# A fused attention and mixture-of-experts block on one core: memory matrices read in place, zeros in eleven pieces, rows evicted a step later, weights scaled on GpSimd

## What was changed

Four edits. (1) PE reads the memory matrices of pairs 0 to 3 in MEMO itself; only pairs 4 to 15 still go through MR, in a list of copies written straight out instead of a loop. (2) The zeros are written in eleven DMAs of up to 8 slots, one behind each of the MR copies of pairs 4 to 14, with a semaphore for each group; the wait for them moves on POOL from ahead of all scatters to ahead of each group's. (3) ACT's eviction of the rows of pair p - 2 moves from the end of step p into step p + 1, behind that step's logarithm and exponential. (4) ACT's sixteen scalings go; POOL makes the product itself, with the scale as an operand broadcast over 512 columns, ahead of its rounding and subtraction, and waits for each of its own three instructions.

```diff
@@ steps @@
             for p in range(PAIRS - 2, PAIRS + 2):
                 step(p, p % 2, p // 2)
+            last()
             route(GROUPS - 1)
@@ sync @@
-            sp.wait_ge(zero_ready, 1)
-            for g in range(GROUPS):
-                sp.dma_start(xg[g].rearrange("(t p) d -> p t d", p=128),
-                             zero[:].rearrange("p (o d) -> p o d", o=1).broadcast_to([128, ST[g] * SH, 2 * D])).then_inc(zeroed, 16)
...
-            sp.wait_ge(w_ready, 1)
-            for j in range(2):
-                memory(0, j)
-            with sp.Fori(1, PAIRS // 2) as n:
-                for j in range(2):
-                    memory(n, j)
+            sp.wait_ge(zero_ready, 1)
+            for p in range(LOOPED, PAIRS):
+                sp.wait_ge(fold_ready, p - EARLY + 1)
+                if p > LOOPED + 1:
+                    sp.wait_ge(mem_done, p - 1)
+                sp.dma_start(MR[:, p % 2, :], MEMO[:, p, :]).then_inc(mr_in[p % 2], 16)
+                clear(p - LOOPED)
@@ gpsimd @@
+            pool.wait_ge(ws_ready, 1)
             for c in range(2 * E):
-                parts = WST[:, c // E, c % E * FF:(c % E + 1) * FF].bitcast(f16)
+                w = WST[:, c // E, c % E * FF:(c % E + 1) * FF]
+                parts = w.bitcast(f16)
                 wt = WT[:, c % 2 * FF:(c % 2 + 1) * FF]
+                nc.gpsimd.tensor_tensor(wt, w, f_scales[:, c // E:c // E + 1].broadcast_to([128, FF]),
+                                        ALU.mult).then_inc(ws_scaled, 1)
                 pool.wait_ge(ws_scaled, c + 1)
                 nc.gpsimd.tensor_copy(parts[:, 0:FF], wt).then_inc(ws_high, 1)
                 pool.wait_ge(ws_high, c + 1)
                 nc.gpsimd.tensor_tensor(parts[:, FF:2 * FF], wt, parts[:, 0:FF], ALU.subtract).then_inc(ws_ready, 1)
+                pool.wait_ge(ws_ready, c + 2)
-            pool.wait_ge(zeroed, 16 * GROUPS)
             def scatter(g):
+                pool.wait_ge(zeroed[g], 16 * (ZERO0[g + 1] - ZERO0[g]))
@@ scalar @@
+            def rows(s):
+                ge(act, parts_turned, s + 1)
+                nc.scalar.activation(ROW[:, ds(s * PT * 2 * D, PT * 2 * D)], psH[:].bitcast(f16), ACT.Copy).then_inc(row_ready, 1)
...
                     nc.scalar.activation(rstd2[:, 2, :], rstd2[:, 1, :], ACT.Exp, scale=-0.5).then_inc(ln2_exp, 1)
+                if has(p - 3):
+                    rows(p - 3)
...
-                if weights:
-                    scale_weights(half - 2, 2 * j)
...
-                if has(r):
-                    ge(act, parts_turned, r + 1)
-                    nc.scalar.activation(ROW[:, ds(r * PT * 2 * D, PT * 2 * D)], psH[:].bitcast(f16),
-                                         ACT.Copy).then_inc(row_ready, 1)
@@ tensor @@
-                    ge(pe, mr_in[j], 16 * (half + 1))
+                    held = MEMO[:, p, :] if isinstance(p, int) and p < LOOPED else MR[:, j, :]
+                    if not isinstance(p, int) or p >= LOOPED:
+                        pe.wait_ge(mr_in[j], 16 * (half - LOOPED // 2 + 1))
+                    elif p >= EARLY:
+                        pe.wait_ge(memo_ready, 2 * (p - EARLY + 1))
```

More of the change, by code:

```diff
@@ L45, in build_adaln_block @@
     EARLY = 2
+    LOOPED = 4
+    ZS = 8
+    ZERO0 = tuple(sum(-(-s // ZS) for s in ST[:g]) for g in range(GROUPS + 1))
     MIX0 = S0[1] // BODY + 3
@@ L173, in build_adaln_block @@
         ones_ready, const_ready, iota_done, route_const = sem("ones_ready"), sem("const_ready"), sem("iota_done"), sem("route_const")
-        zero_ready, zeroed = sem("zero_ready"), sem("zeroed")
+        zero_ready, zeroed = sem("zero_ready"), [sem(f"zeroed{g}") for g in range(GROUPS)]
         setup_link = sem("setup_link")
@@ L224, in links, with steps @@
             return link
-        def steps(eng, step, route, after={}, first_loop={}):
+        def steps(eng, step, route, after={}, last=lambda: None):
             for p in range(-1, 4):
@@ L231, in steps @@
                 after.get(p, lambda: None)()
-            for g, (first, last) in enumerate(((0, 2), (2, 5))):
-                with eng.Fori(first, last) as n:
+            for g, (first, end) in enumerate(((0, 2), (2, 5))):
+                with eng.Fori(first, end) as n:
                     for k in range(2):
-                        step(2 * n + 4 + k, k, n + 2, **(first_loop if g == 0 else {}))
+                        step(2 * n + 4 + k, k, n + 2)
                 route(g)
@@ L359, in ring, with clear @@
                         store(h, n - LAG // RING, k)
[L361 to L366, removed]
-            sp.wait_ge(w_ready, 1)
-            for j in range(2):
-                memory(0, j)
-            with sp.Fori(1, PAIRS // 2) as n:
-                for j in range(2):
-                    memory(n, j)
-            sp.wait_ge(ws_ready, 2 * E + 2)
+            def clear(n):
+                for g, a in enumerate(ZERO0[1:]):
+                    if ZERO0[g] <= n < a:
+                        s = (n - ZERO0[g]) * ZS
+                        rows = xg[g][s * SLOT:min(s + ZS, ST[g]) * SLOT, :].rearrange("(t p) d -> p t d", p=128)
+                        sp.dma_start(rows, zero[:].rearrange("p (o d) -> p o d", o=1).broadcast_to([128, rows.shape[1], 2 * D])
+                                     ).then_inc(zeroed[g], 16)
+            sp.wait_ge(zero_ready, 1)
[5 more added lines that the diff above has]
+                clear(p - LOOPED)
+            sp.wait_ge(ws_ready, 2 * E + 1)
             ring(0)
@@ L527, in _, with step @@
             first_norm(0)
-            def step(p, j, half, weights=False):
+            def step(p, j, half):
                 q, r = p - 1, p - 2
@@ L611, in _ @@
             steps(act, step, route, {0: lambda: first_norm(1), 1: lambda: first_norm(2), 3: lambda: act.wait_ge(ln1_ready, 3)},
-                  first_loop={"weights": True})
+                  last=lambda: rows(PAIRS - 1))
             def gelu(t, k, n, e):
@@ L1070, in step @@
                             last = mm(product(MEMORY, b, t), SIG[b * 64:b * 64 + DM, j, t * TOK:(t + 1) * TOK],
-                                      MR[b * 64:b * 64 + DM, j, :], start=True, stop=True)
+                                      held[b * 64:b * 64 + DM, :], start=True, stop=True)
                     last.then_inc(mem_done, 1)
```

8 lines of the change are left out of this document (3 added, 5 removed).

## The program it belongs to

```
h = layernorm(x) * (1 + ca) + sa
q, k, v = h Wq', h Wk', h Wv';  sq, sk = elu(q) + 1, elu(k) + 1
memory_output = (sq @ memory) / clip(sq @ memory_norm)
local_output  = causal linear attention of sq, sk, v, over its denominator
x = x + ga * ((g * memory_output + (1 - g) * local_output) Wo')
h = layernorm(x) * (1 + cb) + sb
cw = the two largest of softmax(h Wgate') over 8 experts, the rest 0
x = x + gb * sum over experts of cw[e] * (gelu(h W1[e] + b1[e]) W2[e] + b2[e])
```

## Baseline

| | |
|---|---|
| median of three runs | 908.89 us |
| the profiled execution: its own time, its span | 909.11 us, 907.3 us |
| busy: PE, DVE | 421.7 us (46%), 454.2 us (50%) |
| busy: POOL, ACT | 320.7 us (35%), 306.2 us (34%) |
| granted TensorE clock, mean | 0.734 of full speed |
| HBM traffic | 21.75 MB read, 34.90 MB written |

### Its profile

The page is one execution under the profiler, slowest core; times in us unless marked ns, Lnnn a source line. Parts: engine busy times, 40 slices in busy tenths (PEclk is TensorE's granted clock), DMA queues, the critical chain, the costliest instruction groups (busy, mean ns, idle before and its releaser), DMA issues.

```text
span 907.3 us, 14576 instructions
## 1 busy us (share of the span) xinstructions
PE 421.7 (46%) x4184; PEld 356.2 (39%) x4185; DVE 454.2 (50%) x1076; ACT 306.2 (34%) x658; POOL 320.7 (35%) x374
## 2 busy tenths in 40 slices
PE   4101443644104754015525999821499961697000
PEld 3100443633003743014304989710398850485000
DVE  6300784657004784005513888610389950585854
ACT  2200354662003853004303666500266630353000
POOL 3630003364771006760372000377200067312674
PEclk9999776775556876555666999955699985787655
DMA  3998000000110011113112333421133331231432
GB/s 108 333 328 229 4 7 3 4 6 23 52 52 18 6 29 42 52 46 94 38 51 58 100 94 93 98 64 52 46 94 91 87 96 52 72 88 47 140 92 64
DMA packets 127805, 69.22 MB, mean 76 GB/s; under 512 B 53408, under 2 KB 123168, under 8 KB 127520
## 3 DMA queue, kind: packets, MB, share of 16 engines
q1 hardware_dynamic: 119584, 52.09, 21.0%
q0 software_dynamic: 8192, 16.79, 6.4%
HBM read 21.75 MB, written 34.90 MB: 62 GB/s over the span
## 4 chain that ended last, share of the span: by engine, by line
PE 34%; issue 22%; DVE 12%; another core or an unknown queue 11%; SPq 6%; ACT 5%; POOL 5%; DMA 2%; ACTq 1%; DVEq 1%; POOLq 0%
PE psA L1105 15%; PE psA L1093 8%; SPq L329 4%; POOL ROW L481 3%; PE psV L1093 3%; PE psH L1093 3%; PE psH L1007 2%; SPq L320 2%; DVE ATT L722 2%; DMA MR<-MEMO 1%; ACT ROW L604 1%; DVE stats L665 1%; POOL WST L461 1%; DVE w_bound L891 1%
## 5 line engine op out<-in xcount | busy, mean ns | idle before, releaser
L481 POOL DMA_INDIRECT ROW<-slot_out,POS x128 | 136.2, 1064 | 274.5 <-DMA slot_out<-VP 182.6
L1105 PE MATMUL psA<-WST,ATT 128*128 x2040 | 152.5, 226 | 95.0 <-issue 92.2
L470 POOL DMA_INDIRECT slot_rows<-ROW,POS x128 | 124.4, 972 | 156.7 <-DVE EXPT L866 107.0
L1105 PEld LDWEIGHTS psA<-WST,ATT 128*128 128x128 f16 x2040 | 131.1, 101 | 112.5 <-issue 107.0
L924 DVE TENSOR_SCALAR ATT<-ATT,f_scales 128x1024 f16<-128x1024 f32 x85 | 63.9, 752 | 176.3 <-remote 87.2
L619 ACT ACTIVATE ATT<-psA,b1T,f_scales 128x256 f32<-128x256 f32 x172 | 83.0, 562 | 93.1 <-remote 52.3
L926 DVE SCALAR_TENSOR_TENSOR ATT<-ATT,f_scales 128x1024 f16<-128x1024 f32 x85 | 109.2, 1284 | 3.0
L619 ACT ACTIVATE ATT<-psV,b1T,f_scales 128x256 f32<-128x256 f32 x84 | 42.8, 560 | 133.0 <-remote 99.6
L1093 PE MATMUL psA<-WT,WST 128*128 128x256 f16 x516 | 73.2, 292 | 27.8 <-issue 20.2
L1093 PEld LDWEIGHTS psA<-WT,WST 128*128 x516 | 50.0, 103 | 44.3 <-issue 36.3
L1007 PE MATMUL psH<-ident,ATT 128*128 128x128 f32 x64 | 16.0, 397 | 101.6 <-DVE ATT L722 89.5
(11 more groups left out here) (197 smaller groups left out, 798.5 us busy)
## 6 DMA issues: line engine op xcount, KB each, us to landing
slot_out<-VP SPq DMA_DIRECT2D x85, 128.0 KB
slot_rows<-zero SPq DMA_DIRECT2D x2, 3968.0 KB, 32.3
X<-in_x SPq DMA_DIRECT2D x8, 512.0 KB, 7.5
WST<-in_W SPq DMA_DIRECT2D x2, 2048.0 KB, 11.5
out<-X SPq DMA_DIRECT2D x16, 256.0 KB
slot_rows<-zero SPq DMA_DIRECT2D x1, 2944.0 KB, 27.3
slot_rows<-ROW,POS POOLq DMA_INDIRECT x128
GA<-gate_rows SPq DMA_DIRECT2D x1, 2048.0 KB, 9.6
```

Source lines behind the costliest of these rows:

```text
L470: nc.gpsimd.indirect_dma_start(xg[g], bass.IndirectOffsetOnAxis(ap=POS[:, k * TILES + t:k * TILES + t + 1], axis=0), ROW[:, t * 2 * D:(t + ...
L481: nc.gpsimd.indirect_dma_start(YG[:, o:o + D], None, yg[g], bass.IndirectOffsetOnAxis(ap=POS[:, i:i + 1], axis=0)).then_inc(gathered[c % 2 ...
L1105: last = mm(psD[k % 2][:, h * D:(h + 1) * D], a[:, k % 2, i:i + TOK], W2S[:, ds(e * 2 * FF + b * FF + m * D, D)], start=(m == 0 and c == 0 ...
```

## On the chip

The changed kernel takes 847.17 us (median of 9 runs, 836.59 to 849.34), the kernel before on the same chip 909.84. The time lies in the range of 824 to 854 and 12 us above the point. The profiled execution took 847.46 us, with a span of 845.7.

The account below looks back on a forecast made before the run. Bounds named: a 51.45 us DVE wait behind zeros, ACT and POOL waiting for each other in steps 4 to 7, and scatter stops. Gains 52 + 15.7 + 2 + 4 = 73.7 off 909.1 gave 835 us; range 824 to 854.

Parts of the forecast that it names:

- (a): Steps 0 and 1: memory matrices in place and zeros moved end DVE's wait of 51.45 us; gain 52 us, ends 49 and 54.
- (b): Steps 4 to 7: weights off ACT, less 5.6 us of collisions with POOL; gain 15.7 us, ends 2.9 and 21.3.
- (c): Route 0: no wait for ACT's exponential behind weights, fewer collisions; gain 2 us, ends 4.5 and -1.
- (d): Steps 4 to 7 and 10 to 13: exponential ahead of the eviction ends DVE's wait; gain 4 us, ends 0 and 5.2.
- POOL in DVE's way: Rival, steps 4 to 7 and route 0: weights off ACT gain only 2.9 us, route 0 costs 1; 851 us, 12%.
- Zeros beside other work: Rival, from 36 to 87 us: zeros stop engines as scatters do, eleven pieces give back 36.6 us; 872 us, 6%.
- POOL didn't become the bound: Rival, weights and scatters: a far slower POOL product makes the experts wait for scatter 0; slower than before, 1%.
- The scatter windows: While POOL issues indirect DMAs other engines stop, 66 us from step 8 to DVE's next step; left as they are, gain 0.

Follow-up runs that it names:

- e8: The changed kernel with the zeros as three DMAs ahead of the copies, as before, the first four memory matrices still in place: 843.18 us, ratio 0.9297.
- e9: The changed kernel with all sixteen memory matrices copied as before, the zero pieces behind the copies: 858.31 us, ratio 0.9458.
- e1: The changed kernel without the sixteen weight parts on POOL, the weights set to zero behind scatter 0: 831.3 us, ratio 0.9126.
- e6: The changed kernel with POOL's product and subtraction replaced by copies, scaling and low halves left out: 833.73 us, ratio 0.9199.
- e7: The changed kernel with the norm's factor rstd in PSUM and the norm as a SCALAR_TENSOR_TENSOR that takes it from there: 834.7 us, ratio 0.921.
- e5: The changed kernel with each of POOL's three instructions a weight part cut into two of 256 columns: 834.73 us, ratio 0.9202.
- e4: The changed kernel with the eviction of the rows back at the end of ACT's step: 850.26 us, ratio 0.9343.
- e10: The changed kernel with POOL's weight instructions halved and the norm's rstd in PSUM: 831.1 us, ratio 0.9169.
- e11: The changed kernel with the 48 weight instructions put one by one behind the 48 scatters of group 0: 792.22 us, ratio 0.8729.
- e12: The kernel of e11 plus a product of zeros on POOL behind each of the 80 scatters of groups 1 and 2: 749.61 us, ratio 0.8219.

## Review

### Why the prediction came out as it did

*(a) Memory matrices and zeros: right.* 50.8 us against 52. `statistics(2)` began at 44.2 (forecast 43), `weight_bounds` at 65.3 (64), step 4 at 85.3 (84); about 1 us of each is X, as the first norm's statistics that wait for it began 1.1 us later than before (31.05 against 29.93). A piece of zeros held SP for 0.59 us, not for the 3.3 of the prediction; nothing hung on it. What the prediction gave to both edits belongs to the matrices in place alone (e8, e9).

*(b) Weights off ScalarE: the step that failed, mis-sized.* The term said 15.7 with POOL's collisions at 5.6 us, on the sentence "A step has four DVE instructions of that kind (L655, L656, L657, L776)". For these four the price was right: 2.0 and 3.6 us, 5.6 together (e1). Its reason was not, and so the hit was partly luck: that L655 to L657 pass together once one is through doesn't hold in step 5, where the first of them (L651 here) took 1.00 us and the third (L653) 0.89. But the kind was drawn too narrowly. The norm L718 (L722 before), with one input in SBUF, was held in all four steps, 11.5 us, and the variance L792 for 1.9. The 13.4 us are the row that is short in the table. The trace of before could not show the norm held, as it never met POOL's weights there: it runs behind L655 to L657, and in the step of the earlier trace rows L656 waited for the end of POOL's last subtraction of that batch, so that by then POOL was idle. A second half-sentence was wrong too, that only two of POOL's three instructions are of the blocking kind: the rounding, with one input, holds DVE like the others (e6). For this, and for the variance, the trace of before had a sign, in a row of DVE and one of POOL:

```profile
181.81 0.22 DVE L796 TENSOR_SCALAR rstd<-meanvar 128x4 f32<-128x4 f32 x1
```

```profile
181.40 0.61 POOL L459 CAST WST<-WT 128x512 f16<-128x512 f32 x1 [7.89 <-ACT WT L516]
```

The variance takes 0.17 us elsewhere in that trace; here it ends at 182.03, 0.02 us after a rounding. L655 has 0.22 instead of 0.16 twice, at 157.36 and 187.16, and ends by the same 0.02 us after a rounding. The excess is only 0.05 to 0.06 us, but all three ends point at the rounding.

The Trainium skill, GPSIMD Engine Reference, section 8 (Key points), names in one sentence the two kinds of VectorE instruction that contend, those with two SBUF inputs and those in a 2-port perf mode; the prediction took over the one with two SBUF inputs alone. The Trainium skill, VectorE: DVE Perf Modes, section "Mode 2×_2P — use both read ports for one tensor", says which the second kind is: one source, in SBUF, float32 included, and none with a PSUM operand. This case agrees on what is held: 4.16 us for L718 with its operands in SBUF, 1.12 with one in PSUM (e7). It cannot be told from the norm's own time, as four of them take 1.11 us alone (e1) and 1.12 in e7; in longer rows of the changed kernel the two operations do differ, a TENSOR_SCALAR of 1024 columns (L920) taking 0.75 us and a SCALAR_TENSOR_TENSOR of 1024 (L922) 1.28. And the Trainium skill, SBUF — State Buffer, section "SBUF: two separate sides", calls the shared pair an exclusive lock that is held for a whole instruction, not a split of bandwidth; halving POOL's instructions, which took the norm from 4.16 to 2.31 us with POOL busier than before (e5), is what a lock does.

*(c) Route 0: 4.5 instead of 2.* POOL was to work beside it until 135 or later. It did end at 134.6, with 3.1 us a part on average against the 3.2 estimated; but DVE came late, so route 0 began at 141.9, behind all weights.

*(d) Eviction: right in steps 10 to 13* (2.4 of the 2 counted there), nothing in steps 4 to 7, where DVE was later than the exponential anyway (e4).

*The rivals.* "POOL in DVE's way" came true, with 851 us and 12%: its 2.9 us for (b) is near the 4.2 measured in steps 4 to 7, in which the eviction has no part (e4). Its mechanism was right and its rows weren't; it counted the same four instructions. Zeros beside other work stopped nothing (e8). POOL didn't become the bound.

*The scatter windows* kept their length, as forecast, in the first case (76.8 against 76.7 us for steps 8 and 9). From step 14 to the experts 3.2 us were lost; the stretch from the mask of step 14 to that of step 16 was 72.8 us before and 76.1 here, and 75.5 to 77.1 in e1 to e10. Why it was shorter before stays open, as do the 2.8 us that the experts gained. The range held since its upper end was set to take in the first rival, not because the sum was right.

### What to carry to other kernels

Before moving elementwise work to GpSimd, list the VectorE instructions that run beside it and have two inputs in SBUF, and also every TENSOR_SCALAR from SBUF to SBUF, and charge each up to the length of one GpSimd instruction (in the changed kernel an instruction of this kind took 0.3 to 0.7 us more on average, 1.0 at the most); where that is too much, shorten the GpSimd instructions or give the VectorE instruction a PSUM operand. Before pricing a collision from a trace, ask which instructions never met the other engine in it. And when a stretch can't be explained, try an experiment on it: the largest gain of this case, 97 us below the changed kernel, came for the most part out of windows that the prediction left as they were (19 us of it are gained before step 8).

### What the hardware did that I had not expected

With scatters issued back to back (0.96 us each, 0.30 between), the other engines stop after 8 to 9 us and go on for good 5 to 7 us after the last: in the changed kernel DVE waits on "remote" for 7.6, 42.4 and 6.8 us in and behind scatter 0, 56.8 together, and for 12.2 and 44.6 in scatter 1, 56.7 together. With 0.6 to 1.2 us of other POOL work behind each, the 48 of scatter 0 (e11) and all 128 (e12) stop nothing. What the engines wait for isn't shown: in the chain of waits stretches of this kind stand as "another core or an unknown queue", 13% of the changed kernel's span in all. One sign is in PE's timeline: before it stops in scatter 0, the eight matmuls of a memory product (L1070), one block of 0.71 us in the steps before, start one or a few at a time from 165.0 to 169.3 us with 0.35 to 1.18 us of "issue" between, as if PE were short of instructions and not of data; that is not shown either. Whether the distance between two issues counts or the kind of work between them, and how small it may be, wasn't tried; the gathers of results among the experts, also issued back to back, were left alone.
